# A token-mixing and mixture-of-experts layer: first weight splits and table parts moved off GpSimd, small loads split, routing choices placed one pair sooner

## The edit

GpSimd's `split(0, n)` and `table_low` go: ScalarE casts the six high pieces at pairs 5, 6, 7, 9, 10, 11 and VectorE subtracts the low ones a pair later each; VectorE makes all low table parts. The small loads get three semaphores (`router_in`, `proj_in`, `small_in`), and two of them move to SyncE's queue behind the context. TensorE does the router mean and the turning of `wi` ahead of the context; ScalarE copies `cxT`. VectorE takes the first batch's statistics ahead of the repeat marks. TensorE does the first `count` behind the first `depool` and turns. `variance2` to `place` and the offsets move one pair sooner, `mark_slots` of the first two batches to the pair behind their `place`. The diff leaves out declarations and function bodies that are only moved.

```diff
@@ -419,9 +421,12 @@
         y_out = sem("y_out")
         landed = sem("landed")
 
-        SMALL = 7 * 16
+        ROUTER = 4 * 16
+        SMALL = 2 * 16
         SCATTERED = 16 * J
         STEPS = KF * NC
+        HIGH_AT = (5, 6, 7, 9, 10, 11)
+        LOW_AT = (6, 7, 8, 10, 11, 12)
 
         def piece_src(e, n):
 
@@ -477,6 +482,8 @@
             for a, n in ((0, P), (1, NQB)):
                 sp.dma_start(cx[0:n, a, :, :],
                              ctx_in[:, a * P:a * P + n, :].rearrange("b q d -> q b d")).then_inc(ctx_in_sem, 16)
+            sp.dma_start(g_bc[:, :], g_init[0:D].partition_broadcast(P)).then_inc(small_in, 16)
+            sp.dma_start(b_row[:, 0:D], b_in.rearrange("(a d) -> a d", a=1)).then_inc(small_in, 16)
             for b in range(B):
                 sp.dma_start(xs[:, b * J:(b + 1) * J, :],
                              x[b].rearrange("(p j) d -> p j d", j=J)).then_inc(x_in[b], 16)
@@ -592,29 +599,9 @@
 
                 wait_alone(pool, stage_in[n], 16 * (e + 1), pool_passed)
                 hi, lo = piece_dst(0, n), piece_dst(1, n)
-                cast, done = (w_hi, w_ready) if e == 0 else (down_cast, down_ready)
-                pool.tensor_copy(hi, piece_stage(e, n)).then_inc(cast, 1)
-                pool.wait_ge(cast, n + 1 if e == 0 else 2 * (e - 1) + n - UPS + 1)
-                pool.tensor_tensor(lo, piece_stage(e, n), hi.bitcast(F32), ALU.subtract).then_inc(done, 1)
-
-            def table_low(b):
-
-                pool.wait_ge(mid_ready, SPLITS * (b + 1))
-                pool.wait_ge(w_ready, 3)
-                pool.wait_ge(table_ready, 2 * b)
-                g = slice((SPLITS - 1) * TAIL, SPLITS * TAIL)
-                pool.tensor_tensor(table[g, b, 1, :], tr[g, 1, :], table[g, b, 1, :], ALU.subtract)\
-                    .then_inc(table_ready, 1)
-                pool.wait_ge(table_ready, 2 * b + 1)
-                pool.tensor_tensor(table[:, b, 3, :], tr[:, 0, :], table[:, b, 2, :], ALU.subtract)\
-                    .then_inc(table_ready, 1)
-
-            for n in range(NPIECE):
-                split(0, n)
-                if n + 1 == 3:
-                    for b in range(1, B):
-                        table_low(b)
-
+                pool.tensor_copy(hi, piece_stage(e, n)).then_inc(down_cast, 1)
+                pool.wait_ge(down_cast, 2 * (e - 1) + n - UPS + 1)
+                pool.tensor_tensor(lo, piece_stage(e, n), hi.bitcast(F32), ALU.subtract).then_inc(down_ready, 1)
 
             pool.wait_ge(filled, 16)
 
@@ -699,12 +686,10 @@
             ch = Chain(act, act_chain)
             act.preload_act_table(ACT.Sqrt)
             with nc.allow_non_contiguous_dma(reason="columns of a few hundred numbers"):
-                act.dma_start(wr[:, :, :], w_r.rearrange("(c p) e -> p c e", p=P)).then_inc(small_in, 16)
-                for col, row in ((gcol, g_res), (icol, g_init[0:D]), (bcol, b_in)):
-                    act.dma_start(col[:, :], row.rearrange("(c p) -> p c", p=P)).then_inc(small_in, 16)
-            act.dma_start(wi[:, :, :], w_in.rearrange("(c p) d -> p c d", p=P)).then_inc(small_in, 16)
-            act.dma_start(b_row[:, 0:D], b_in.rearrange("(a d) -> a d", a=1)).then_inc(small_in, 16)
-            act.dma_start(g_bc[:, :], g_init[0:D].partition_broadcast(P)).then_inc(small_in, 16)
+                act.dma_start(wr[:, :, :], w_r.rearrange("(c p) e -> p c e", p=P)).then_inc(router_in, 16)
+                for col, row in ((icol, g_init[0:D]), (bcol, b_in), (gcol, g_res)):
+                    act.dma_start(col[:, :], row.rearrange("(c p) -> p c", p=P)).then_inc(router_in, 16)
+            act.dma_start(wi[:, :, :], w_in.rearrange("(c p) d -> p c d", p=P)).then_inc(proj_in, 16)
             act.wait_ge(power_ready, 1)
             act.activation(powers[:, 0, :], power_row[:, 0:P], ACT.Copy).then_inc(powers_ready, 1)
             for i, p0 in ((1, P), (2, 0)):
@@ -718,80 +703,89 @@
...
+            for b in range(B):
+                act.wait_ge(cxt_done, b + 1)
+                act.activation(cxT[:, b, :, :], p_cxT[b], ACT.Copy).then_inc(cxt_read, 1)
             act.wait_ge(root_in, 1)
             act.activation(rms[:, :, :], rms[:, :, :], ACT.Sqrt).then_inc(root_out, 1)
...
+            def split_high(n):
+
+                act.wait_ge(stage_in[n], 16)
+                act.activation(piece_dst(0, n), piece_stage(0, n), ACT.Copy).then_inc(w_hi, 1)
+
+            root1(0)
             act.wait_ge(wiT_done, 1)
+            act.wait_ge(router_in, ROUTER)
             for k in range(KD):
                 act.activation(wiT[:, k, 0:D], p_wiT[:, k, :], ACT.Copy, scale=gcol[:, k:k + 1]).then_inc(wiT_ready, 1)
             act.wait_ge(m_done, 1)
             for k in range(KD):
                 act.activation(wiT[:, k, D:NV], p_m[:, k, :], ACT.Copy, scale=gcol[:, k:k + 1]).then_inc(wiT_ready, 1)
             act.activation(wiT[:, :, NV:NW], wrx[:, :, 0:E], ACT.Copy).then_inc(wiT_ready, 1)
+            act.wait_ge(small_in, SMALL)
             act.activation(b_row[:, D:NV], p_b, ACT.Copy).then_inc(b_ready, 1)
...
-            root1(0)
             normalise1(0)
-            copy_counts(0)
             normalise1(1)
             table_high(0)
             copy_h(0)
             table_middle(0)
+            copy_counts(0)
             copy_h(1)
             normalise1(2)
             normalise1(3)
@@ -813,10 +807,12 @@
                     normalise1(g + 3)
                 if g:
                     spread(g - 1)
-                if b + 1 < B and b and m == 0:
-                    root1(b + 1)
-                if b and m == 1:
+                if g in (3, 4):
+                    root1(g - 1)
+                if b and m == 0:
                     root2(b - 1)
+                if g in HIGH_AT:
+                    split_high(HIGH_AT.index(g))
                 if b and m >= 2:
                     normalise2(b - 1, range(3 * (m - 2), 3 * (m - 1)))
                 if b >= 2 and m == 0:
@@ -888,6 +884,16 @@
             pe.matmul(p_cum[:, 0, :, :], upper[:, :], half_f[:, 0, :, :], start=True, stop=True)
             pe.matmul(p_cum[:, 1, :, :], ones[:, :], half_f[:, 0, :, :], start=True, stop=False)
             pe.matmul(p_cum[:, 1, :, :], upper[:, :], half_f[:, 1, :, :], start=False, stop=True).then_inc(cum_done, 1)
+            pe.wait_ge(router_in, ROUTER)
+            pe.wait_ge(halves_done, 1)
+            for k in range(KD):
+                mm = pe.matmul(p_mean, ones[:, :], wr[:, k, :], start=(k == 0), stop=(k == KD - 1))
+            mm.then_inc(mean_done, 1)
+            pe.wait_ge(proj_in, 16)
+            for k in range(KD):
+                for c in range(KD):
+                    mm = pe.transpose(p_wiT[:, k, c * P:(c + 1) * P], wi[:, c, k * P:(k + 1) * P], idn)
+            mm.then_inc(wiT_done, 1)
             pe.wait_ge(ctx_in_sem, 32)
             for b in range(B):
                 for a, n in ((0, P), (1, NQB)):
@@ -901,15 +907,6 @@
                 mm = pe.matmul(p_bc[:, h, :, :].rearrange("p b q -> p (b q)"), ones[:, :],
                                diag[:, h * n:(h + 1) * n, :].rearrange("p b q -> p (b q)"), start=True, stop=True)
             mm.then_inc(bc_done, 1)
-            pe.wait_ge(small_in, SMALL)
-            pe.wait_ge(halves_done, 1)
-            for k in range(KD):
-                mm = pe.matmul(p_mean, ones[:, :], wr[:, k, :], start=(k == 0), stop=(k == KD - 1))
-            mm.then_inc(mean_done, 1)
-            for k in range(KD):
-                for c in range(KD):
-                    mm = pe.transpose(p_wiT[:, k, c * P:(c + 1) * P], wi[:, c, k * P:(k + 1) * P], idn)
-            mm.then_inc(wiT_done, 1)
             pe.wait_ge(wrx_ready, 1)
             for k in range(KD):
                 for c in range(KD):
@@ -1010,10 +1007,10 @@
                                    start=(i == 0), stop=(i == KJ - 1))
                 mm.then_inc(tab_done, 1)
 
-            count(0)
             depool(0)
             turn(0)
             turn(1)
+            count(0)
             G = PAIRS * B
             for g in range(G):
                 b, m = g // PAIRS, g % PAIRS
@@ -1023,9 +1020,9 @@
                 if g + 1 < B:
                     depool(g + 1)
                     count(g + 1)
-                if b and m == 3:
+                if b and m == 2:
                     offsets(b - 1)
-                if g in (PAIRS * 2 + 1, PAIRS * 3 + 1):
+                if b >= 2 and m == 0:
                     tabulate(b - 2)
 
@@ -1174,6 +1171,13 @@
 
 
             dve.wait_ge(consts_ready, 3)
+            dve.wait_ge(router_in, ROUTER)
+            dve.wait_ge(mean_done, 1)
+            dve.scalar_tensor_tensor(wrx[:, :, 0:E], p_mean.unsqueeze(1).to_broadcast([P, KD, E]), -1.0 / D,
+                                     wr[:, :, :], ALU.mult, ALU.add).then_inc(wrx_ready, 1)
+            dve.wait_ge(wrx_ready, 1)
+            dve.tensor_tensor(gwr[:, :, :], wrx[:, :, :], icol[:, :].unsqueeze(2).to_broadcast([P, KD, NM]),
```

(99 more changed lines are left out.)

## The program it belongs to

```python
# x [4,1024,256]; ctx [4,154,512]; lens [4,154] int32; E = 8 experts, F = 1024, top 2
ln = layernorm(x)
h  = rmsnorm(ln, g_res) @ W_in.T + b_in
s  = decayed running sum over the 154 rows of rmsnorm(ctx, g_init)[..., :256]
# row of s for each token: cumsum of the marks at cumsum(lens) - 1
x  = x + (s[b, plug] + h + ln)          # depooling plus residuals
# routing of the 4096 tokens
xf = layernorm(x)
logits = clip(xf @ Wr)
top_v, top_i = top_k(logits, 2)         # softmax weights of the two
pos = place of each choice within its expert (cumsum over tokens), cap = 1280
h  = silu(xe @ W1[e]) * (xe @ W3[e])    # for each expert e
y  = h @ W2[e]
out = x + sum over the two choices of weight * y
```

## The kernel as it stood

| | value |
|---|---|
| measured, median of 3 | 779.33 us (778.19 to 782.29) |
| profiled execution | 776.34 us, span 774.5 us |
| TensorE busy | 697.9 us (90%) |
| VectorE busy | 449.3 us (58%) |
| GpSimd busy | 369.5 us (48%) |
| ScalarE busy | 292.3 us (38%) |
| mean granted TensorE clock | 0.967 |

### Profiler output for the unedited kernel

One profiled execution on the slowest core, in us unless ns is written; L12 is line 12 of the kernel. 1 busy time (PEld: TensorE's weight loads), 2 busy tenths in 40 slices (PEclk: granted clock), 3 DMA queues, 4 the chain that ended last, 5 costly groups with the idle time before them and its releaser, 6 DMA issues. The chain is left out here.

```text
span 774.5 us, 11540 instructions
## 1 busy us (share of the span) xinstructions
PE 697.9 (90%) x3696; PEld 599.7 (77%) x3697; DVE 449.3 (58%) x937; ACT 292.3 (38%) x637; POOL 369.5 (48%) x346
## 2 busy tenths in 40 slices
PE   3599768288799999999999999999999999999994
PEld 2455657177688999889789988988999789889884
DVE  4854866763347564557566547566474466465562
ACT  3154756532135223423333325225233333342260
POOL 4501543455460655227658450557466317566552
PEclk9998989679999999999999999999999999999998
DMA  8500133327220432133142320421422232221110
GB/s 294 193 1 1 55 126 113 132 59 230 70 73 10 154 102 68 34 132 106 54 137 74 108 65 10 163 88 52 166 90 84 36 103 88 89 36 43 50 38 26
DMA packets 39092, 68.72 MB, mean 89 GB/s; under 512 B 13229, under 2 KB 26420, under 8 KB 38044
## 3 DMA queue, kind: packets, MB, share of 16 engines
q1 hardware_dynamic: 24362, 39.93, 14.7%
q0 software_dynamic: 13200, 28.10, 13.0%
q10 hardware_dynamic: 1506, 0.41, 0.2%
HBM read 53.13 MB, written 23.59 MB: 99 GB/s over the span
## 5 line engine op out<-in xcount | busy, mean ns | idle before, releaser
L858 ACT ACTIVATE sg<-ps 128x384 f32<-128x384 f32 (+3 forms) x160 | 83.8, 524 | 337.9 <-PE ps L1060 337.9
L1094 PE MATMUL ps<-w_use,act_h 128*128 128x512 f32 (+1 forms) x536 | 194.7, 402 | 5.6 <-DVE part L1494 3.9
L659 POOL DMA_INDIRECT out_dram<-part,put x80 | 81.2, 1015 | 235.9 <-DVE part L1494 216.8
L1473 DVE TENSOR_TENSOR hm<-sg,ps 128x384 f32<-128x384 f32 (+3 forms) x160 | 95.0, 594 | 159.4 <-ACT sg L858 156.5
L1096 PE MATMUL ps<-w_use,act_l 128*128 128x256 f32 (+1 forms) x536 | 152.4, 284 | 0.0
L1058 PE MATMUL ps<-xl_short,w_use 128*128 128x384 f32 (+2 forms) x384 | 128.0, 333 | 4.3 <-DVE xl_short L1411 1.8
L1461 DVE TENSOR_TENSOR act_l<-hm,act_h 128x384 fp32r<-128x384 f32 (+3 forms) x160 | 129.0, 806 | 1.5
L1059 PE MATMUL ps<-xh_short,w_use 128*128 128x384 f32 (+2 forms) x384 | 126.7, 330 | 0.0
L1060 PE MATMUL ps<-xh_short,w_use 128*128 128x384 f32 (+2 forms) x384 | 126.6, 330 | 0.0
L1094 PEld LDWEIGHTS ps<-w_use,act_h 128*128 128x128 f32 (+1 forms) x536 | 101.1, 189 | 31.1 <-issue 4.2
L1058 PE MATMUL ps<-xl_long,w_use 128*128 128x512 f32 x256 | 101.4, 396 | 1.8 <-PEq L1112 1.8
(11 more groups left out here) (227 smaller groups left out, 859.8 us busy)
## 6 DMA issues: line engine op xcount, KB each, us to landing
stage_up<-in_L_ffn_W_dram SPq DMA_DIRECT2D x34, 512.0 KB, 5.3
stage_down<-in_L_ffn_W_dram SPq DMA_DIRECT2D x14, 512.0 KB, 4.9
xs<-in_x_dram SPq DMA_DIRECT2D x4, 1024.0 KB, 13.1
out_dram<-xs SPq DMA_DIRECT2D x4, 1024.0 KB, 4.0
token_rows<-hn SPq DMA_DIRECT2D x4, 1024.0 KB, 5.5
rows<-token_rows,take POOLq DMA_INDIRECT x83, 2.8
part<-out_dram,put POOLq DMA_INDIRECT x80, 2.9
out_dram<-part,put POOLq DMA_INDIRECT x80, 2.4
```

Source lines behind the costliest of these rows:

```text
L659: pool.indirect_dma_start(out_rows, bass.IndirectOffsetOnAxis(ap=put[:, at_col:at_col + 1], axis=0), part[c][:, t, :], None, bounds_check= ...
L858: act.activation(sg[f % 2][:, 0:n], p_g[f % 2][:, 0:n], ACT.Silu).then_inc(sg_ready, 1)
L1094: pe.matmul(p_y[t % 2][0:m, :], act_h[:, f, ts], w2_use[:, f, :, :].rearrange("p h d -> p (h d)"), start=(f == 0), stop=False)
L1473: dve.tensor_tensor(hm[f % 2][:, 0:n], sg[f % 2][:, 0:n], p_u[f % 2][:, 0:n], ALU.mult)\
```

## Measured

New time over old: 0.9901, so faster.

The changed kernel took 772.09 us (median of 6, 769.4 to 774.28) against 778.8 us for the kernel before (median of 6 in the same comparison). The ratio is 0.9901, with a 95% interval of 0.9873 to 0.9929: 6.7 us faster where 22 us was forecast, and outside the forecast range. The changed kernel's profiled execution took 770.01 us, with a span of 768.3 us.

A forecast was written before the change was run, and what follows sets the result against it. The front was taken as a chain in which TensorE waits for VectorE and small loads, ahead of an expert loop that TensorE fills. Savings of 11 + 7 + 4 = 22 us gave 779.3 - 22 = 757 us, range 748 to 768.

The forecast's parts named there:

- Start, forecast 11 us: Start of the front: TensorE's first depooling at about 27 us instead of 38.22 us, saving about 11 us.
- the 27 us: Start: expected time of the first depooling, with small loads split, statistics first, cxT copied by ScalarE and GpSimd silent.
- GpSimd slows VectorE: Start: VectorE spends 2.30 us on 8 elements while GpSimd is busy; middle: a few us from VectorE no longer slowed.
- Pairs, forecast 7 us: Middle: choices and marks one pair sooner save about 10 us plus a few, less VectorE's added work; 7 us net.
- the step on the end of the front: After the last attend: moving the third batch's choices and their placing ahead of the last residual saves about 4 us.
- The loop does not change: Expert loop: the forecast said that earlier weight loads and the loop itself do not change.
- The forecast of slower: Splits on VectorE and ScalarE hold back each attend and `wi` still arrives at 18 us: 785 us; slower 0.03.

The follow-up runs named there:

- the other kernel with the same pairs: Changed kernel with 80 never executed instructions put ahead of VectorE's expert loop, so that its code lies elsewhere: 767.15 us, ratio 0.9825.

## Afterwards

### Why the prediction missed

**The main cause.** The change brought 6.7 us (778.8 to 772.09 us), and that gain is the front's start and end: in the traces TensorE's first matmul on the depooling table comes 8.8 us sooner and the end of the front is 3.2 us shorter, together 12.0 us. The 16 pairs between them gave nothing (91.0 to 92.7 us) and the expert loop took 4.1 us back. The start's gain has two parts. With the small loads split and the work reordered, TensorE's first depooling starts at 26.5 us instead of 38.2 us; how much of this the loads give, and how much each reordering, no run separates. With GpSimd silent, VectorE is not slowed behind it: with the six splits alone put back on GpSimd, the first depooling still started at 26.4 us, but the first matmul on the table came 4.7 us later, at 44.0 instead of 39.3 us.

**Start, forecast 11 us: 8.8 us.** The first depooling was put at 27 us and came at 26.5 us; the arrival of `wi`, put at 14 us, was 12.7 us. GpSimd's silence, named among the reasons for the 27 us, had no part in them: with its splits put back, GpSimd began the first at 21.7 us, when the statistics that VectorE now takes first were done, and the depooling came as early. The step that failed is to stop the count at the depooling. The rest of the first attend waits for the table and the one-hot rows, and the change put the first count behind the depooling. Its copy ended at 37.4 us, and VectorE made the last table part behind the rows that wait for it, so 2.9 of the 11.7 us won were lost again. This is read from the order in the trace; no run put the count back.

**GpSimd slows VectorE: right.** The comparisons with the positions took VectorE 3.73 us for two with GpSimd splitting and 0.88 us without. In the kernel before, VectorE's operation of 8 elements a partition ran from 30.69 to 32.99 us, and the subtraction of GpSimd beside it from 30.57 to 32.97 us:

```profile
30.57 2.40 POOL L598 TENSOR_TENSOR w_use<-stage_up,w_use 128x1024 fp32r<-128x1024 f32 x1
```

The Trainium skill's page SBUF — State Buffer (Who interferes with whom) says that VectorE and GpSimd share one pair of ports, and that the one that takes it first holds it for its whole instruction while the other waits. These traces agree: the small operation ended with GpSimd's, and took 0.16 us where GpSimd was silent.

**Pairs, forecast 7 us: 1.7 us longer in the one profile.** This step of the sum failed most. It took TensorE's waits for the choices' totals (`tot`) and for the marks, about 10 us, as time that goes when the choices are made earlier.

- Of the 10 us, 3.05 us were no time of the pairs: the third batch's wait for `tot` stood behind the last attend, in the same 3.8 us that the step on the end of the front booked as 4 us. So some 3 us were counted twice.
- The offsets that need `tot` moved forward together with the choices, so TensorE waited for it one pair sooner, and no less: 8.4 us in three waits, all in the pairs, against 7.0 us in the kernel before. With the choices, offsets and marks put back where they were, the waits were 4.0, 3.3 and 3.05 us, the last again behind the last attend; the kernel took 773.72 us, and the only stretch that clearly changed was the end.
- With only the offsets and places late again, the waits for `tot` in the pairs fell to 0.2 us, but those for normalised rows and marks rose by 6.4 us together, and the kernel took 770.91 us. In the pairs the wait that TensorE shows is the one that ends last of several of like length.
- In the changed kernel TensorE's idle time in the pairs did fall, but only from 14.4 to 12.7 us, and its busy time rose from 76.7 to 80.0 us.
- The forecast charged VectorE's six added splits against the gain, at about 1.3 us each; they took 1.22 us each. With them on GpSimd again, and ScalarE's six too, TensorE's idle time in the pairs was 10.8 us instead of 12.7, so all twelve cost some 2 us, or 3 us against the 13.9 us of the other kernel with the same pairs.

**The clock was left out of the sum.** Two kernels with the same instructions in the pairs took 92.7 and 98.6 us there, at a mean granted clock of 0.89 and 0.86 of 2.4 GHz, and TensorE's busy time was 80.0 and 84.7 us. One profile of this stretch does not measure 2 us, and a gain of 7 us in it is hardly more than the 5.9 us by which these two differ.

**End of the front, forecast 4 us: 3.2 us.** Right in mechanism and nearly in size. With the choices back, the end took 20.1 us instead of 17.2.

**The loop does not change: wrong, by 4.1 us in the trace.** In the changed kernel VectorE stands idle for about 3.1 us at the start of seven experts while instruction packets arrive: 43 in the loop against 8. It came with ten instructions more ahead of VectorE's loop. With 80 skipped instructions in front of it, with the read of a count for the branch over them, and nothing else changed, the stalls went, the loop took 614.7 us instead of 619.1, and the kernel 767.15 us. With 13 instructions more in the kernel before, the stalls appeared there, the loop grew from 615.0 to 617.2 us and the kernel from 779.69 to 781.44 us. In all, the four profiles with stalls have loops of 617.2 to 620.0 us, and the three without 614.7 to 615.0 us. In the changed kernel 2.8 of the 4.1 us are TensorE's waits for VectorE behind the stalls. The rest is covered by one wait for partial rows in the first expert, 5.8 us against 3.9 us in the kernel before. It was 3.9 us too in a run that has the stalls, so it does not come from them; its cause is open.

The Trainium skill's page Runtime: NRT & Kernel Launch (Instruction fetch mechanics) says that an engine holds two blocks of 256 instructions, that it fetches ahead in order only, and that a taken branch to code outside the two stalls until that code is fetched. By that rule, as an estimate, a loop that spans 324 instructions, as VectorE's does in the compiled kernels, has no stall if it begins in the first 188 of a block. The runs: with 370 and 374 compiled instructions ahead of the loop there was no stall, with 380 and 383 there were stalls, with 465 none. Counted from the start of the compiled program these are places 114, 118, 124, 127 and 209 of a block, which does not fit; it fits only if some 65 to 70 more instructions, which no count here has, run ahead of the program. So the runs show that the place of the code decides, and that ten instructions suffice; that this rule is the reason is not shown. The packets here carried 8 KB each (0.35 MB in 43), half of the page's block of 16 KiB.

**The forecast of slower.** The way to 785 us, through the splits on VectorE and ScalarE and a late `wi`, did not come about; `wi` was early, and the splits cost 2 to 3 us of TensorE's time at most.

**Open:** when the half clock falls into TensorE's busy time. Over all profiles the length of the pairs follows that busy time (76.5 to 84.7 us), and neither the choices nor the splits alone move the pairs clear of this spread. Open too is how the stalls lengthen the loop of the kernel before, where TensorE's waits for VectorE explain 0.5 of 2.2 us.

### What to carry to other kernels

Before a wait is booked as a gain, look for what would end next if it were gone; where several chains of like length feed TensorE, taking out one wait only shows the next. Check that no wait is booked in two stretches of a sum. When work is moved off GpSimd, the gain is VectorE's speed where the two overlap on the critical path, here 4.7 us, and not the time of the moved work. After any edit ahead of a long loop, look for idle time on "issue" at its start and for instruction packets in it: moving the code alone made the kernel before 0.3% slower and the changed kernel 0.8% faster.

### What the hardware showed that was not expected

- Ten compiled instructions more on VectorE, ahead of a loop of 324, went with about 3.1 us of idle time in each pass but the first, and 35 instruction packets more. In the changed kernel TensorE waited only some 0.4 us longer in each of these passes.
- VectorE's operations under GpSimd's splits took 3.13 us instead of 0.88 us (two one-hot rows) and 2.46 us instead of 0.42 us (a table part of 32 x 265), and one of 8 elements a partition 2.30 us instead of 0.16 us.
- The granted clock's half level took 20 us of the pairs in one execution and 28 us in another, of the same instructions there, and TensorE's busy time went from 80.0 to 84.7 us.
